# Two Mamba scans with a feed-forward block: the tail of the convolution path one tick later

## What was changed

Four entries of the tick tables are moved. XC_TICK is the tick in which ScalarE takes the tanh of block b; GpSimd's product follows in the tick behind it. P_TICK is the tick of the projection to dt, B and C, with ScalarE's copy one tick later. D_TICK is the tick of each delta projection, with its softplus terms one and two ticks later and GpSimd's products three later. The first tanh and the second to fourth D stay where they are. The bank table is worked out anew from these entries.

```diff
-XC_TICK = (8, 10, 13, 16)
-P_TICK = 18
-D_TICK = (19, 22, 24, 27)
+XC_TICK = (8, 11, 14, 17)
+P_TICK = 19
+D_TICK = (20, 22, 24, 27)
```

## The program it belongs to

```python
xz = einsum('bld,ed->ble', x, in_w); xh, z = split(xz, 2)
xc = silu(conv1d(xh, conv_w, width 4) + conv_b)
dt, B, C = split(einsum('bld,ed->ble', xc, xproj_w), [32, 48])
delta = softplus(einsum('blr,dr->bld', dt, dt_w) + dt_b)
dA = exp(delta * A);  dBu = delta * B * xc
h_t = h_{t-1} * dA_t + dBu_t;  y_t = sum_s(h_t * C_t)
y = (y + xc * D) * silu(z);  return einsum('bld,od->blo', y, out_w)
...
x = layernorm(x + mamba_pair(x));  x = layernorm(x + ffn(x))
# ffn: down(silu(gate(x)) * up(x)), 1536 hidden, int weights times 1/127
```

## Where the time went without the edit

| | |
|---|---|
| time, median of 3 | 4575.74 us (4570.12 to 4575.94) |
| the profiled execution | 4564.77 us, span 4563.0 us |
| VectorE busy | 4212.9 us (92%) |
| GpSimd busy | 4006.5 us (88%) |
| TensorE busy | 3715.8 us (81%) |
| ScalarE busy | 2929.8 us (64%) |
| chain that ended last | DVE 33%, POOL 19%, PE 19%, issue 15%, ACT 7% |

### Profiler output for the unedited kernel

The page is one execution under the profiler, slowest core; times in us unless marked ns, Lnnn a source line. Parts: engine busy times, 40 slices in busy tenths (PEclk is TensorE's granted clock), DMA queues, the critical chain, the costliest instruction groups (busy, mean ns, idle before and its releaser), DMA issues.

```text
span 4563.0 us, 61238 instructions
## 1 busy us (share of the span) xinstructions
PE 3715.8 (81%) x14592; PEld 2078.7 (46%) x14592; DVE 4212.9 (92%) x4445; ACT 2929.8 (64%) x6242; POOL 4006.5 (88%) x2284
## 2 busy tenths in 40 slices
PE   2445888888888888888889888888988888888888
PEld 0112544444445454544445454445545454444566
DVE  2999999999999999999999999999999999999951
ACT  4656666676676676667667666667666666766531
POOL 4889999999999999999999999999999999999841
PEclk7667999999999999999999999999989999999999
DMA  3544556445455544555554455554545565454532
GB/s 119 161 146 123 164 158 178 148 131 152 144 169 161 171 143 129 160 151 169 166 162 139 140 148 157 166 165 148 150 132 160 155 176 158 133 155 135 166 101 80
DMA packets 332575, 680.82 MB, mean 149 GB/s; under 512 B 87104, under 2 KB 88384, under 8 KB 332160
## 3 DMA queue, kind: packets, MB, share of 16 engines
q1 hardware_dynamic: 332160, 676.19, 50.8%
HBM read 583.58 MB, written 92.27 MB: 148 GB/s over the span
## 4 chain that ended last, share of the span: by engine, by line
DVE 33%; POOL 19%; PE 19%; issue 15%; ACT 7%; SPq 2%; DMA 2%; DVEq 1%; ACTq 0%; POOLq 0%
PE misc L488 16%; DVE dA L968 14%; DVE states L978 11%; POOL states L840 10%; POOL tmp L852 4%; PE y L488 4%; ACT dA L651 3%; DVE states L968 2%; DVE hid L1000 2%; POOL xc L859 1%; POOL xh L854 1%; DVE misc L1014 1%; SPq L421 1%; ACT tmp L674 1%; DMA dd_rep<-dd_scratch 1%
## 5 line engine op out<-in xcount | busy, mean ns | idle before, releaser
L840 POOL TENSOR_TENSOR states<-dd_rep,b_rep 128x1024 f32<-128x1024 f32 x1024 | 2407.2, 2365 | 228.8 <-PE y L488 146.9
L968 DVE TENSOR_TENSOR_SCAN dA<-dA,carry,states 128x512 f32<-128x512 f32 x1856 | 2344.5, 1277 | 76.3 <-ACT dA L651 73.0
L651 ACT ACTIVATE dA<-dd_rep,a_neg 128x512 f32<-128x512 f32 x2048 | 1329.4, 682 | 809.1 <-DVE states L978 737.1
L488 PE MATMUL misc<-xnT,gate_up_w 128*128 128x256 f32 x6144 | 1432.1, 391 | 69.5 <-ACT xnT L744 56.8
L488 PEld LDWEIGHTS misc<-xnT,gate_up_w 128*128 128x128 f32 x6144 | 1176.9, 195 | 437.6 <-issue 251.2
L978 DVE TENSOR_TENSOR states<-dA,c_rep 128x1024 f32<-128x1024 f32 x928 | 1117.7, 1204 | 0.2 <-ACT carry L631 0.2
L488 PE MATMUL y<-states,fold 128*32 128x512 f32 x4096 | 619.8, 732 | 524.7 <-DVE states L978 524.5
L488 PE MATMUL misc<-down_w,hid 128*128 128x512 f32 x1536 | 687.0, 594 | 0.8 <-DVE xn L945 0.8
L488 PE MATMUL misc<-x_in,in_w 128*128 128x512 f32 x1024 | 522.4, 635 | 80.7 <-DVE xn L945 52.7
L488 PEld LDWEIGHTS y<-states,fold 128*32 128x32 f32 x4096 | 123.1, 124 | 905.0 <-issue 620.2
L488 PEld LDWEIGHTS misc<-down_w,hid 128*128 128x128 f32 x1536 | 289.2, 190 | 367.2 <-issue 360.7
(11 more groups left out here) (65 smaller groups left out, 3326.9 us busy)
## 6 DMA issues: line engine op xcount, KB each, us to landing
dd_rep<-dd_scratch SPq DMA_DIRECT2D x4096, 64.0 KB, 2.0
gate_up_w<-gu_scratch SPq DMA_DIRECT2D x384, 512.0 KB, 4.5
dd_scratch<-dd SPq DMA_DIRECT2D x128, 512.0 KB, 5.5
b_rep<-bc_scratch SPq DMA_DIRECT2D x256, 128.0 KB, 2.9
c_rep<-bc_scratch SPq DMA_DIRECT2D x256, 128.0 KB, 3.1
x_in<-xT_dram SPq DMA_DIRECT2D x32, 512.0 KB, 4.4
res<-x_dram SPq DMA_DIRECT2D x16, 1024.0 KB, 6.3
out_dram<-xn SPq DMA_DIRECT2D x32, 512.0 KB, 3.6
```

Source lines behind the costliest of these rows:

```text
L488: return nc.tensor.matmul(out_, lhsT, rhs, start=(k == 0), stop=(k == n - 1), skip_group_check=True)
L651: nc.scalar.activation(dA[:, k % 2, j, :], dd_rep[:, r, 0, :], ACT.Exp, scale=a_neg[:, hh, BLK * b + r, 2 * p + j:2 * p + j + 1]).then_inc ...
L840: nc.gpsimd.tensor_tensor(states[:, k % SLOTS, :, :], dd_rep[:, r, 1, :].unsqueeze(1).broadcast_to([P, 2, T]), b_rep[:, 2 * p:2 * p + 2, : ...
L968: last = nc.vector.tensor_tensor_scan(h, dA[:, k % 2, j, :], states[:, k % SLOTS, j, :], carry[:, hh, BLK * b + r, n1:n1 + 1], ALU.mult, A ...
```

## Forecast, written ahead of the run

The prediction took VectorE, busy 92% of the span, to bound the kernel, with only its idle time to win. A gain of 43 us less 16 us for the delta bank gave about 27 us, so 4548 us, range 4510 to 4582 us.

## Timing with the edit

| | before | after |
|---|---|---|
| time, median of 4 | 4573.36 us (4570.12 to 4575.94) | 4634.45 us (4630.86 to 4637.85) |
| span of the profiled execution | 4563.0 us | 4629.1 us |
| VectorE busy | 4212.9 us | 4217.9 us |
| ScalarE busy | 2929.8 us | 2928.7 us |
| GpSimd busy | 4006.5 us | 4004.8 us |

The account below looks back on a forecast made before the run.

Parts of the forecast that it names:

- The change removes ScalarE's wait for the conv sums in front of the tanh: ScalarE, second to fourth tanh: two ticks behind GpSimd's sums, the wait of 67.8 us in 3400 us is over when ScalarE arrives.
- That gives VectorE 1.35 us per half, 43 us in all: VectorE's scans behind the tanhs: 0.95 us back at the fourth block, about 0.4 of 0.96 at the third, times 32.
- Against it, 16 us for the delta bank in tick 22: First delta projection holds its bank until VectorE's tick 22, where two other jobs want banks: a loss of 16 us.
- The same 16 us as a size: Cost put on the later first delta projection's longer hold of its bank: 0.5 us per half, 16 us.
- The strongest way to the other side, 4597 us by the bank in every half: Tick 22's gate job waits for the delta bank, VectorE loses 2 us per half: 4597 us; slower by over 0.2%: 0.17.

## Review

### Why the prediction was wrong

The forecast was 4548 us, faster; measured were 4634.45 us, slower by 61 us. **The main cause is the store of the first delta block**, the DMA that carries delta and delta times x of the first channel block to memory. It left one gate job later in SyncE's order, landed about 5.3 us after its issue, and kept one of only two buffers from the third softplus block: ScalarE waited 86.0 us for it between 600 and 4000 us, where it had waited 8.3 us, and VectorE's idle time in tick 25, just behind it, rose from 8.6 to 37.1 us. With this store alone put back by one tick the kernel took 4596.38 us, and with a third buffer, the store still late, 4599.6 us. The two give back 38 and 35 of the 61 us. TensorE's mean granted clock doesn't account for the loss by itself: it was 0.917 to 0.922 before, 0.915 to 0.918 after and 0.921 to 0.924 with the store put back, and the kernel with the highest, 0.924 to 0.926 with the tanh ticks alone moved, was still slower than the one before.

- *The change removes ScalarE's wait for the conv sums in front of the tanh.* Right: from 67.8 us to none in the 3400 us.
- *That gives VectorE 1.35 us per half, 43 us in all.* Wrong in size. Two late scans seen in one half (0.95 and 0.96 us), in ticks 17 and 14, were to give back 0.95 and 0.4 us in every half. VectorE's waits for the decays fell only from 69.7 to 59.0 us in the 3400 us, 14 us in the span. The idle times of ticks 14 and 17 (21.8 and 15.9 us) went altogether, and 9.4 and 17.5 us came up in ticks 12 and 15: the moved tanh steps, about 1.2 us each, shared their new ticks 11 and 14 with two taps, in 11 also with two steps of a norm in every other half, and in 14 with two copies of the turned norm. So most of ScalarE's wait for the sums was time that it had to spare, and the reading that fits the two traces is that VectorE was held by how much ScalarE had to do within one tick; no run takes this apart. I had allowed for it at one block only.
- *Against it, 16 us for the delta bank in tick 22.* The first delta projection holds its PSUM bank one tick longer, and this was the only cost that the forecast saw in moving it. Here its main step failed: it followed the projection's bank and not what comes behind it, and put the wait for the store at nothing. The chain runs projection, softplus, GpSimd's two products, store, and the buffer that the third block needs. In the half looked at before the change the store would have landed near 2083.1 us and the third block began at 2085.42 us, so some 2.3 us were to spare. Moving the first projection by one tick while the third stayed took more than that, as a tick is about 4 us. The forecast also read TensorE's 89.4 us of waits for banks as a steady cost; they are of the whole span, with one of 12.6 us among them, and from 600 to 4000 us they were 28.8 us before and 53.3 us after. With the projections alone moved the kernel took 4640.83 us, so they carry the whole loss.
- *The same 16 us as a size.* With the store's part taken out, 23 to 26 us are left above the kernel before, by the two runs on the store. VectorE's wait for gate tanhs (0.8 us before, 22.6 after) stands mostly in tick 23, behind the gate job that takes the bank of the first delta projection. In the changed kernel it came to 1.84 to 3.12 us in 8 of 25 halves, 16.0 us together, where TensorE's mean granted clock in the 4 us ahead of the gate result was 0.60 to 0.73; in the other 17 halves the clock was 1.00 and the wait at most 0.16 us. With the projections alone moved, the banks were the same, the clock stood at 1.00 there in every half, and no wait of tick 23 was above 0.16 us. So in this tick the longer hold of the bank cost VectorE time only where TensorE ran part of the gate job at its lower clock, a term that the forecast didn't have. Why the clock fell in this place stays open; in the changed kernel TensorE idled 48.3 us in 25 times for GpSimd's last product ahead of the projection P, which it doesn't with the projections alone moved.
- *What the forecast left out besides.* VectorE has 17.6 us of idle time in tick 21 and had none: 11.3 us for softplus terms and 6.3 us, in 8 halves, for gate tanhs. Idle time is there in every kernel whose first delta projection stands in tick 20 (11.1 to 24.2 us) and in neither of the two that have it in tick 19. For the softplus terms, the reading that fits is that unit 20 leaves its product to GpSimd, so VectorE arrives early at the first block's softplus terms, which ScalarE has just begun; this rests on the traces and no run takes it apart. Scaled to the span, the rise of tick 21 is 24 us and that of tick 23 is 21 us, and what the tanh ticks give pays some of it back.
- *The strongest way to the other side, 4597 us by the bank in every half.* Its price was 2 us in every half. The time that is left without the store's part (4596.38 and 4599.6 us) came near it by chance, as the long waits came in 8 halves of 25 in the changed kernel and in 11 in each of those two. The loss of the store was in neither way.

The tanh ticks alone, with the projection left in tick 18, took 4590.26 us, 0.35% slower than before (interval 0.23 to 0.48%): the projection then waits for GpSimd's last product in the same tick, and VectorE waits 38.6 us behind it. So neither half of the change gains by itself.

### What to carry to other kernels

When a job in a software pipeline is moved by one step, follow its result to the last consumer and to the buffer that it holds, the DMA and its place in the issuing engine's order included: a wait row of 8.3 us in 11 times, just above zero, was the sign that this loop had little to spare. A wait on an engine with slack is worth only what the engine behind it idles; sum that engine's idle time by step over the whole stretch, and ask what the step that takes the work already has in it. Before one block of those that share a ring of buffers is moved, give the ring one more buffer (35 of 61 us here) or put its store ahead of the load that waits (38 of 61 us). Moving the second and third block along, with the third buffer in place, was no remedy here: it put other gate jobs on held banks, and the kernel took 4689.21 us. And price a wait for TensorE at both levels of its clock.

### What the runs showed of the hardware that was not expected

A store of 512 KB took a median of 5.2 us to land, and one whose data was ready stood 4.00 us at SyncE behind a load that waited for TensorE. No busy time shows this: the DMA rate of the page (mean 149 and 147 GB/s) looks the same in both kernels.

One gate job took 3.89 us from the freed bank to ScalarE's row at a granted clock of 1.00, and 5.57 us at a mean of 0.69. Behind it VectorE waited at most 0.16 us at the full clock and 1.84 to 3.12 us where part of it ran at the lower one, so in tick 23 the same bank table was nearly free with the projections alone moved and cost 16.0 us of 3400 in the changed kernel.
